# Another order of the same steps in the software pipeline of a graph stage

## The chip, the cores and the metric

The kernel runs on one core of one Trainium2 chip. The metric is the device time of one execution in microseconds. Engines: TensorE (PE in rows), VectorE (DVE), ScalarE (ACT), GpSimd (POOL), SyncE (SP, which issues transfers).

## The reference

x has 128 graphs of 128 nodes with 256 features; adj is 128 x 128 and serves all graphs. One layer is two parts, each on the whitened rows of its input and each added to it:

```
def graph_part(x):                      # on layernorm(x)
    h  = relu(layernorm(L_norm @ x @ Wc + bc))      # L_norm from adj and its largest eigenvalue
    x1 = h + x
    q, k, v = x1 @ Wq, x1 @ Wk, x1 @ Wv             # 4 heads of 64
    o  = softmax(mask(q k^T / 8, adj > 0)) v
    x2 = layernorm(x1 + o @ Wo + bo)
    return layernorm(x2 + gelu(x2 @ W1 + b1) @ W2 + b2)     # hidden width 512

def expert_part(t):                     # on layernorm of the result
    probs = softmax(t @ router.T); two best of 8 experts, weights made to sum to 1
    return t + sum(weight_e * (gelu(t @ w1[e] + b1[e]) @ w2[e] + b2[e]))
```

## The kernel before

Three stages follow each other: a preparation (weights, eigenvalue; to about 92 us), the graph stage (to about 1484 us) and the expert stage. Only the graph stage is touched.

The graph stage handles 32 groups (NG) of 4 graphs (T), 512 rows each. It is a software pipeline written out by hand: each engine has a function `tick(u)` that lists its steps in a fixed order, and `pipeline` calls it for u = 0, 1, 2, ... In it `m3 = u.back(3)` is group u - 3, so a step under `if m3.active(NG)` works for a group three ticks after that engine's tick of the group's own number. Ticks are counted by each engine for itself. The first ten ticks and the last seven are written out, the ones between are a loop. Between engines nothing but semaphores sets the order: `wait_ge(name, group.n(1))` waits until the step of that name is done for the group.

A group's path, with the engine that does it:

- x_in is loaded (SP), its statistics and the scale are taken (DVE, with a Ln and an Exp on ACT, called root), x0 is whitened (ACT).
- mix_graph on PE (L1204), a copy xps and its low half (ACT, DVE L816), then h on PE (L1238); hb: statistics, centring, scale, ReLU and sum give x1 (DVE).
- x1 is transposed (PE L1191), copied to x1s in a 16-bit high and low half (ACT L608, DVE L816); q and k (L1223), v (L1238), copied by ACT; scores in two halves (L1251).
- Each half of the scores is capped, its maximum taken (DVE), exponentials (ACT), reciprocal (DVE), normalise (POOL L499), turn_probs (PE L1257), copy pT (ACT), mix_values (PE L1266), copy oT (ACT).
- w_o (PE L1213), yb and x2 (DVE), x2's transposes (PE L1191), x2s (ACT, DVE); FFN-1 in two halves (PE L1223), GELU with a table load (ACT), FFN-2 (PE L1213).
- zb and two layer norms with the rest of the residual x_res, to which POOL has added BE3 (DVE); the rows t are whitened to row_out (ACT), transposed (PE L1191), copied; logits (PE L1274).
- The two best experts (DVE), ranks (PE L1281, L1285), slots (DVE); POOL scatters the rows to the experts' lists in DRAM (L505, eight transfers a group).

Four PSUM tensors D0 to D3 of 1024 columns are shared by all these products; a step that writes one waits for whoever read it last. Helper functions such as `transposed`, `split_cols`, `project`, `centre` and `rescale` carry one line number for all their uses.

Of the kernel before, what the change touches and what calls it, by code (L numbers as in the profile page):

```python
# [87 lines left out]
def build_program(nc, x, adj, Wc, bc, g1, be1, Wq, Wk, Wv, Wo, bo, g2, be2, W1, b1, W2, b2, g3, be3,  # L88
# [30 lines left out]
    with ctx:  # L119
# [267 lines left out]
        def _(sp):  # L387
# [76 lines left out]
        def _(pool):  # L464
# [87 lines left out]
        def _(act):  # L552
# [31 lines left out]
            def tick(u):  # L584
                m0, m1, m2, m3, m4, m5, m6 = (u.back(k) for k in (0, 1, 2, 3, 4, 5, 6))
                if m4.active(NG):
                    act.wait_ge(f1_done[0], m4.n(1))
                    gelus(D2, 0).then_inc(hid_ready[0], 1)
                    act.wait_ge(f1_done[1], m4.n(1))
                    gelus(D1, 1).then_inc(hid_ready[1], 1)  # L590
                    load_tables(EXP_LN)
                if m2.active(NG):
                    act.wait_ge(stats_step[1], m2.n(0, 3, 3))
                    act.activation(lnv[:, 1], mv[:, 1, :, 1], ACT.Ln, bias=eps[:, 0:1]).then_inc(root_step[1], 1)
                    act.wait_ge(root_step[1], m2.n(0, 2, 1))
                    act.activation(root0[:, 1], lnv[:, 1], ACT.Exp, scale=-0.5).then_inc(root_step[1], 1)
                if m3.active(NG):
                    act.wait_ge(pT_done[0], m3.n(1))
                    act.activation(flat(pT[:, 0:4]), D2[:, 0:512], ACT.Copy).then_inc(pT_ready[0], 1)
                    act.activation(flat(pT[:, 4:8]), D2[:, 512:1024], ACT.Copy).then_inc(pT_ready[0], 1)  # L600
                    act.wait_ge(nmx_ready[1], m3.n(1))
                    exps(1).then_inc(exp_done[1], 1)
                if m5.active(NG):
                    act.wait_ge(refine_step[4], m5.n(0, 5, 5))
                    whiten(row_out[:, m5.par(), :, RES:ROW1], zb, shifts[:, 4], rstd1).then_inc(r_ready, 1)
                if m2.active(NG):
                    act.wait_ge(x1T_done, m2.n(0, 2, 2))
                    act.activation(flat(x1s[:, 0]), D0[:, :], ACT.Copy, scale=1.0).then_inc(x1hi_ready, 1)  # L608
                if m3.active(NG):
                    act.wait_ge(pv_done[0], m3.n(1))  # L610
                    act.activation(oT[:, :, 0:256], D2[:, 0:512].rearrange("p (c n) -> p c n", c=KC), ACT.Copy).then_inc(oT_ready[0], 1)
                    act.wait_ge(pT_done[1], m3.n(1))
                    act.activation(flat(pT[:, 0:4]), D3[:, 0:512], ACT.Copy).then_inc(pT_ready[1], 1)
                    act.activation(flat(pT[:, 4:8]), D3[:, 512:1024], ACT.Copy).then_inc(pT_ready[1], 1)
                if m5.active(NG):
                    act.wait_ge(d_ready, m5.n(1))
                    act.activation(e_top[:, :], d_top[:, :], ACT.Exp).then_inc(e_ready, 1)
                if m1.active(NG):
                    act.wait_ge(refine_step[0], m1.n(0, 4, 4))
                    whiten(x0[:, m1.par()], x_in[:, m1.par()], shifts[:, 0], rstd[:, 0]).then_inc(x0_ready, 1)  # L620
                if m4.active(NG):
# [827 lines left out]
```

## Time and profile before

| | us |
|---|---|
| median of 3 runs | 2028.37 |
| lowest, highest | 2026.4, 2029.24 |
| the profiled execution | 2026.87 |
| its span, first to last instruction | 2025.1 |
| TensorE busy | 1827.6 (90%) |
| VectorE busy | 1668.8 (82%) |
| ScalarE busy | 1278.5 (63%) |
| GpSimd busy | 788.3 (39%) |

The shares are means over three stages with different limits. TensorE's busy time in the slices shows where it has gaps, and the granted clock (1.00 is 2.4 GHz, 0.50 is 1.2 GHz) stands beside it. Matmuls overlap, so the length of a step is the start of the next one less its own.

### The profile page before, as it was taken

Reading aid. Unit: us, or ns where it says so; the run is one execution under the profiler, and the core shown is the slowest. Engines: PE = TensorE matmul, PEld = TensorE weight load, DVE = VectorE, ACT = ScalarE, POOL = GpSimd, SP = SyncE. Lnnn points to the kernel's source line nnn. Section 1 sums busy time; section 2 is a strip of 40 time slices with the busy share of each in tenths; the row PEclk is TensorE's granted clock in tenths of the full one; section 3 lists DMA queues with packets and bytes.
Section 4 is the critical chain, followed back from the end, with each engine's and each line's share of the span. In section 5 each row is a group of like instructions: output and inputs, shape, how many; then the busy total and the mean of one; then the engine's idle time right before and its main releaser. Section 6 shows DMA issues by size and latency. Waiting matters only on the chain.

```text
span 2025.1 us, 45504 instructions
## 1 busy us (share of the span) xinstructions
PE 1827.6 (90%) x13636; PEld 1430.1 (71%) x13637; DVE 1668.8 (82%) x5312; ACT 1278.5 (63%) x3107; POOL 788.3 (39%) x665
## 2 busy tenths in 40 slices
PE   2369999999999999999999999999529999699996
PEld 1247777777777777777777777777428887588885
DVE  4358898999899999999899989987548888588886
ACT  2045777677776777677767776776316666366664
POOL 0001134323432334223432343234327666466675
PEclk9979999999999999999999999999769999899998
DMA  5701012211121112211221122111258877677773
GB/s 154 219 11 43 22 53 67 92 54 53 61 89 60 53 60 79 70 53 61 66 83 53 52 68 89 42 43 58 81 210 233 235 232 229 209 230 236 235 231 93
DMA packets 148955, 220.91 MB, mean 109 GB/s; under 512 B 20443, under 2 KB 105437, under 8 KB 148704
## 3 DMA queue, kind: packets, MB, share of 16 engines
q1 hardware_dynamic: 118624, 135.26, 24.3%
q0 software_dynamic: 30208, 84.33, 11.1%
q8 instruction: 38, 0.62, 0.1%
q14 instruction: 85, 0.70, 0.1%
HBM read 118.36 MB, written 105.35 MB: 110 GB/s over the span
## 4 chain that ended last, share of the span: by engine, by line
PE 86%; DVE 4%; SPq 2%; DMA 2%; issue 2%; ACT 1%; POOL 1%; DVEq 0%; ACTq 0%; POOLq 0%
PE D L1223 16%; PE D L1213 16%; PE D L1416 10%; PE D L1398 9%; PE D L1238 8%; PE D L1266 5%; PE D L1191 4%; PE D L1251 3%; PE D L1204 3%; PE D L1257 3%; PE D L1384 3%; PE D L1274 3%; PE D L1198 1%; SPq L408 1%; DVE st L789 1%
## 5 line engine op out<-in xcount | busy, mean ns | idle before, releaser
L499 POOL TENSOR_TENSOR prob<-prob,rinv 128x1024 f32<-128x1024 f32 x64 | 121.1, 1892 | 803.9 <-DVE rinv L881 748.9
L505 POOL DMA_INDIRECT choice_rows<-row_out,slot_now x256 | 262.7, 1026 | 216.5 <-DVE row_out L916 144.2
L1416 PE MATMUL D<-m_w,prob 128*128 x1728 | 221.1, 275 | 18.1 <-issue 12.3
L1213 PE MATMUL D<-w_f,hid 128*128 128x256 f32 x1024 | 226.2, 379 | 0.0
L1213 PEld LDWEIGHTS D<-w_f,hid 128*128 128x128 f32 x1024 | 194.6, 190 | 29.4
L1416 PEld LDWEIGHTS D<-m_w,prob 128*128 128x128 f16 x1728 | 156.6, 97 | 76.5 <-issue 48.4
L540 POOL DMA_INDIRECT partial_sums<-x,idx x144 | 165.2, 1147 | 111.1 <-DVE x L1148 69.4
L561 ACT ACTIVATE prob<-prob,nmx 128x128 f32<-128x128 f32 x512 | 197.6, 392 | 4.2 <-DVE nmx L855 3.5
L540 POOL DMA_INDIRECT out_dram<-x,idx x144 | 161.9, 1124 | 97.1 <-DVE x L1148 55.5
L694 ACT ACTIVATE prob<-D,m_b 128x256 f16<-128x256 f32 x288 | 121.0, 471 | 122.3 <-PE D L1398 122.3
L1223 PE MATMUL D<-x1s,w_qkv 128*128 128x512 f16 x768 | 178.3, 382 | 2.4 <-DVE x1s L816 2.4
L1223 PE MATMUL D<-x2s,w_f 128*128 128x512 f16 x768 | 171.6, 380 | 2.5 <-DVE x2s L816 1.9
L580 ACT ACTIVATE row_out<-zb,shifts,rstd 128x256 f32<-128x256 f32 x256 | 132.6, 591 | 12.1 <-DVE shifts L1049 8.5
L1223 PEld LDWEIGHTS D<-x2s,w_f 128*128 128x128 f16 x768 | 72.6, 98 | 92.1 <-DVE x2s L816 8.8
L1223 PEld LDWEIGHTS D<-x1s,w_qkv 128*128 128x128 f16 x768 | 73.0, 98 | 86.3 <-DVE x1s L816 2.8
L1137 DVE SCALAR_TENSOR_TENSOR x<-D,m_b 128x512 f32<-128x512 f32 x144 | 99.6, 692 | 41.0 <-issue 37.8
L1127 DVE TENSOR_TENSOR prob<-hid,prob 128x512 f16<-128x512 f32 x144 | 100.0, 695 | 26.9 <-ACT hid L694 23.0
L694 ACT ACTIVATE hid<-D,m_b 128x256 f32<-128x256 f32 x288 | 121.1, 480 | 0.0
L1213 PE MATMUL D<-w_o,oT 128*128 128x256 f32 x512 | 115.7, 379 | 0.0
L1398 PE MATMUL D<-x1s,m_w 128*128 128x256 f16 x864 | 110.1, 278 | 0.4 <-issue 0.2
L1213 PEld LDWEIGHTS D<-w_o,oT 128*128 128x128 f32 x512 | 97.3, 190 | 16.2
L1398 PE MATMUL D<-x2s,m_w 128*128 128x256 f16 x864 | 106.6, 273 | 0.3 <-issue 0.3
(249 smaller groups left out, 4296.7 us busy)
## 6 DMA issues: line engine op xcount, KB each, us to landing
row_out<-choice_rows SPq DMA_DIRECT2D x36, 516.0 KB, 4.1
x_in<-in_x_dram SPq DMA_DIRECT2D x32, 512.0 KB, 4.3
x_res<-in_x_dram SPq DMA_DIRECT2D x32, 512.0 KB, 4.9
x<-choice_rows SPq DMA_DIRECT2D x18, 516.0 KB
row_out<-choice_rows SPq DMA_DIRECT2D x36, 258.0 KB, 2.9
row_out<-partial_sums SPq DMA_DIRECT2D x36, 256.0 KB
choice_rows<-blank SPq DMA_DIRECT2D x24, 258.0 KB
x_in<-choice_rows SPq DMA_DIRECT2D x9, 516.0 KB
```

The lines of the kernel that those rows point to most:

```text
L499: return pool.tensor_tensor(prob[:, jj], prob[:, jj], rinv[:, jj].unsqueeze(2).to_broadcast([P, 8, P]), ALU.mult)
L505: pool.indirect_dma_start(out=slots[k], in_=row_out[:, g.par(), j, 0:slots[k].shape[1]], in_offset=None, out_offset=bass.IndirectOffsetOnA ...
L540: pool.indirect_dma_start(out=(partial, out_rows)[k], in_=y_out[b.off % NY][:, j, :], in_offset=None, out_offset=bass.IndirectOffsetOnAxis ...
L561: last = act.activation(prob[:, jj, i], prob[:, jj, i], ACT.Exp, bias=nmx[:, jj, i:i + 1], scale=float(1 / np.sqrt(HD)), accum_out=rsum[:, ...
L580: last = act.activation(dst[:, j], src[:, j], ACT.Identity, bias=shift[:, j:j + 1], scale=scale[:, j:j + 1])
L694: last = act.activation(dst[:, m, 0:BLK], D1[:, b.par() * 512 + m * BLK:b.par() * 512 + (m + 1) * BLK], ACT.Gelu, bias=m_b1[:, ds(e * KC + ...
L1213: last = pe.matmul(bank[:, j * D:(j + 1) * D], lhs[:, c, j * P:(j + 1) * P], w[:, c], start=False, stop=(j % 2 == 1 and c == chunks - 1))
L1223: last = pe.matmul(bank[:, m * GT:(m + 1) * GT], w[:, a, c, col + m * P:col + (m + 1) * P], parts[:, b, c], start=(n == 0), stop=(n == len ...
L1238: last = pe.matmul(bank[:, j * D:(j + 1) * D], parts[:, b, c, j * P:(j + 1) * P], w[:, a, c], start=(bias is None and n == 0), stop=(end a ...
L1266: last = pe.matmul(bank[r * HD:(r + 1) * HD, col:col + P], v[:, g.par(), 2 * jj + j, h * HD:(h + 1) * HD], pT[:, r * 4 + j * 2 + m], start ...
L1398: last = pe.matmul(D1[:, b.par() * 512 + m * BLK:b.par() * 512 + (m + 1) * BLK], m_w1[:, ds(e * ES + (a * KC + c) * D + m * P, P)], tS[b.p ...
L1416: last = pe.matmul(D2[:, b.par() * 512 + j * D:b.par() * 512 + (j + 1) * D], hS[:, b.par(), p, c, j * P:(j + 1) * P], m_w2[:, ds(e * ES + ...
```

## The change

Every engine's `tick` of the graph stage is rewritten. The instructions of a group are the same, one for one; their order within a tick, the tick of many steps and the PSUM tensor of most products differ. By TensorE's own ticks:

| step | before | after |
|---|---|---|
| mix_graph, h | 1 | 0 |
| x1's transposes | 1 | 1 |
| q, k, v, both scores, turn_probs of half 0 | 2 | 1 |
| mix_values 0 and 1, turn_probs of half 1 | 3 | 2 |
| w_o | 3 | 3 |
| x2's transposes | 3 | 4 |
| FFN-1, FFN-2 | 3 | 5 |
| t's transposes | 4 | 6 |
| logits | 4 | 7 |
| ranks | 5 | 7 |

x2's transposes are issued in two halves apart from each other. The new order on TensorE, whole:

```diff
+                m0, m1, m2, m3, m4, m5, m6, m7 = (u.back(k) for k in (0, 1, 2, 3, 4, 5, 6, 7))
+                if m7.active(NG):
+                    if m6.active(NG):
+                        pe.wait_ge(zb_ready, m6.n(0, 2, 2))
+                    pe.wait_ge(tT_ready, m7.n(1))
+                    logits(D1[:, 0:512]).then_inc(lg_done, 1)
+                    if m7.active(NG):
+                        pass
+                    elif m5.active(NG):
+                        pe.wait_ge(x2lo_ready, m5.n(1))
+                    project(D0, oT, w_o, KC, BIAS_O).then_inc(wo_done, 1)
+                        pe.wait_ge(pT_ready[0], m2.n(0, 2, 2))
+                    split_cols(D3, w_f1, 0, x2s).then_inc(f1_done[0], 1)
+                    if m7.active(NG):
+                        pe.wait_ge(lg_ready, m7.n(1))
+                if m2.active(NG):
+                    if m5.active(NG):
+                        pe.wait_ge(hid_ready[0], m5.n(1))
+                    pe.wait_ge(pT_ready[0], m2.n(0, 2, 2))
+                    mix_values(m2, D3[:, 0:512], 0).then_inc(pv_done[0], 1)
+                if m0.active(NG):
+                    pe.wait_ge(x0_ready, m0.n(1))
+                    mix_graph(D2, x0[:, m0.par()]).then_inc(xp_done, 1)
+                if m7.active(NG):
+                    if m5.active(NG):
+                        pe.wait_ge(hid_ready[0], m5.n(1))
+                    pe.wait_ge(picked_ready, m7.n(1))
+                    ranks(D3[:, 512:1024]).then_inc(rank_done, 1)
+                if m1.active(NG):
+                    pe.wait_ge(x1lo_ready, m1.n(1))
+                    split_cols(D0, w_qkv[:, 0], 0, x1s).then_inc(q_done, 1)
+                    if m5.active(NG):
+                        pe.wait_ge(hid_ready[1], m5.n(1))
+                    split_cols(D1, w_qkv[:, 1], 0, x1s).then_inc(k_done, 1)
+                if m4.active(NG):
+                    if m1.active(NG):
+                        pe.wait_ge(q_ready, m1.n(1))
+                    transposed(x2[:, m4.par()], D0, HALVES[0]).then_inc(x2T_done, 1)
+                if m2.active(NG):
+                    if m0.active(NG):
+                        pe.wait_ge(xplo_ready, m0.n(1))
+                    pe.wait_ge(prob_ready[1], m2.n(1))
+                    turn_probs(D2, 1).then_inc(pT_done[1], 1)
+                if m1.active(NG):
+                    pe.wait_ge(k_ready, m1.n(1))
+                    scores(D1, 0).then_inc(sc_done[0], 1)
+                    if m7.active(NG):
+                        pe.wait_ge(count_ready, m7.n(1))
+                    scores(D3, 1).then_inc(sc_done[1], 1)
+                if m4.active(NG):
+                    transposed(x2[:, m4.par()], D0, HALVES[1]).then_inc(x2T_done, 1)
+                if m0.active(NG):
+                    if m2.active(NG):
+                        pe.wait_ge(pT_ready[1], m2.n(0, 2, 2))
+                    pe.wait_ge(xplo_ready, m0.n(1))
+                    split_rows(D2, w_c, xps).then_inc(h_done, 1)
+                if m5.active(NG):
+                    if m1.active(NG):
+                        pe.wait_ge(sc_capped[0], m1.n(1))
+                    pe.wait_ge(hid_ready[1], m5.n(1))
+                    project(D1, hid, w_f2, HC, BIAS_2).then_inc(f2_done, 1)
+                if m1.active(NG):
+                    pe.wait_ge(sc_capped[1], m1.n(1))
+                    split_rows(D3, w_qkv[:, 2], x1s).then_inc(v_done, 1)
+                if m6.active(NG):
+                    if m4.active(NG):
+                        pe.wait_ge(x2lo_ready, m4.n(1))
+                    pe.wait_ge(t_ready, m6.n(1))
+                    transposed(row_out[:, m6.par()], D0, ALL).then_inc(tT_done, 1)
+                if m2.active(NG):
+                    if m0.active(NG):
+                        pe.wait_ge(hb_ready, m0.n(0, 2, 2))
+                    mix_values(m2, D2[:, 0:512], 1).then_inc(pv_done[1], 1)
+                if m1.active(NG):
+                    pe.wait_ge(v_ready, m1.n(1))
+                    pe.wait_ge(prob_ready[0], m1.n(1))
+                    turn_probs(D3, 0).then_inc(pT_done[0], 1)
```

ScalarE: k is copied right behind q, and the whitening of row_out waits for the scatters of two groups back under other names of ticks:

```diff
+                if m2.active(NG):
+                    act.wait_ge(q_done, m2.n(1))
+                    act.activation(flat(qT[:, :, :]), D0[:, :], ACT.Copy, scale=1 / WS).then_inc(q_ready, 1)
+                    act.wait_ge(k_done, m2.n(1))
+                    act.activation(flat(kT[:, :, :]), D1[:, :], ACT.Copy, scale=1 / WS).then_inc(k_ready, 1)
...
+                    if m9.active(NG):
+                        act.wait_ge(scattered[m9.par()], m9.same_done(128))
+                    whiten(row_out[:, m7.par(), :, 0:D], zb, shifts[:, 4], rstd[:, 4]).then_inc(t_ready, 1)
```

The rest of ScalarE's new order in one tick is: copy xps; roots 2 and 4; copies of q and k; pT of half 1; Ln 0; x2s; row_out (t); root 0; exponentials of half 0; row_out (residual); v; copy of t; oT of half 1; root 3; pT of half 0, first part; root 1; pT, second part; x0; exponentials of half 1; GELU 0; x1s; GELU 1 and the table back; oT of half 0; the weights' Exp.

VectorE's new order in one tick is: statistics 0; cap and maximum of half 0; cap of half 1; hb and its statistics, with the reciprocal of half 0 between; maximum of half 1; low half of x2; zb and statistics 3, with aggregate 1 and the rest of root 0 between; x2; centring of hb; copy of the logits; centring of zb; two best; rescale of hb; yb; x1 in two halves; one-hot; reciprocal of half 1; picked; rescale of zb; statistics 2, the low half of x1, statistics 4; weights; low half of xps; positions and slots, with the end of roots 4 and 2 between; centring of yb.

POOL and SP, whole:

```diff
             def tick(u):
-                m3, m4, m6 = (u.back(k) for k in (3, 4, 6))
-                if m3.active(NG):
-                    pool.wait_ge(rinv_ready[0], m3.n(1))
-                    normalise(0).then_inc(prob_ready[0], 1)
-                if m6.active(NG):
-                    own_wait(pool, const_ready, (weights_ready, m6.n(1)))
-                    scatter(m6, 0)
-                if m3.active(NG):
-                    pool.wait_ge(rinv_ready[1], m3.n(1))
-                    normalise(1).then_inc(prob_ready[1], 1)
-                if m4.active(NG):
-                    pool.wait_ge(xres_loaded, m4.n(1, 16))
-                    pool.tensor_tensor(x_res[:, :, :], x_res[:, :, :], rows[:, BE3].unsqueeze(1).to_broadcast([P, T, D]), ALU.add).then_inc(xres_ready, 1)
+                m0, m3, m5, m6 = (u.back(k) for k in (0, 3, 5, 6))
                 if m6.active(NG):
                     scatter(m6, 1)
                     scatter(m6, 2)
+                if m0.active(NG):
+                    pool.wait_ge(rinv_ready[0], m0.n(1))
+                    normalise(0).then_inc(prob_ready[0], 1)
+                if m6.active(NG):
                     scatter(m6, 3)
+                if m0.active(NG):
+                    pool.wait_ge(rinv_ready[1], m0.n(1))
+                    normalise(1).then_inc(prob_ready[1], 1)
+                if m5.active(NG):
+                    own_wait(pool, const_ready, (slot_ready, m5.n(1)))
+                    scatter(m5, 0)
+                if m3.active(NG):
+                    pool.wait_ge(xres_loaded, m3.n(1, 16))
+                    pool.tensor_tensor(x_res[:, :, :], x_res[:, :, :], rows[:, BE3].unsqueeze(1).to_broadcast([P, T, D]), ALU.add).then_inc(xres_ready, 1)
 
...
             def tick(u):
-                m1, m3, m5, m6 = (u.back(k) for k in (1, 3, 5, 6))
-                if m1.active(NG):
-                    if m3.active(NG):
-                        sp.wait_ge(x0_ready, m3.n(1))
-                    sp.dma_start(x_in[:, m1.par()], x_v[:, ds(m1.n(0, T), T), :]).then_inc(x_loaded[m1.par()], 16)
-                if m5.active(NG):
-                    if m6.active(NG):
-                        sp.wait_ge(xn_ready, m6.n(0, 2, 2))
-                    sp.dma_start(x_res[:, :, :], x_v[:, ds(m5.n(0, T), T), :]).then_inc(xres_loaded, 16)
+                m0, m2, m6, m7 = (u.back(k) for k in (0, 2, 6, 7))
+                if m0.active(NG):
+                    row = m0.n(0, T)
+                    if m2.active(NG):
+                        own_wait(sp, const_ready, (stats_step[0], m2.n(0, 2, 1)), (x0_ready, m2.n(1)))
+                    sp.dma_start(x_in[:, m0.par()], x_v[:, ds(row, T), :]).then_inc(x_loaded[m0.par()], 16)
+                if m6.active(NG):
+                    row = m6.n(0, T)
+                    if m7.active(NG):
+                        sp.wait_ge(xn_ready, m7.n(0, 2, 2))
+                    sp.dma_start(x_res[:, :, :], x_v[:, ds(row, T), :]).then_inc(xres_loaded, 16)
 
```

## Rows read from the trace of the kernel before

**Rows 1.** Windows: us range, length, busy time (x instructions) by engine, granted clock, DMA share, GB/s.
```profile
92.65:188.00 95.35, 71.43 (x468) 53.57 (x468) 59.00 (x157) 42.62 (x114) 9.89 (x5) 0.87 0.07 23
351.90:1331.70 979.80, 979.34 (x7122) 757.84 (x7121) 897.38 (x3234) 709.99 (x1774) 339.96 (x263) 1.00 0.21 65
1376.00:1469.50 93.50, 67.62 (x443) 51.01 (x441) 57.24 (x255) 45.71 (x105) 38.02 (x34) 0.86 0.22 74
```
**Rows 2.** Waits of PE, 200 to 1300 us: total us, times, longest us.
```profile
PE D L1223 <- DVE x2s L816: 0.4, 1, 0.4
```
**Rows 3.** Timeline of PE, one tick: start us, us, engine, line, op, out<-in, shapes, xcount.
```profile
1331.70 1.04 PE L1191 MATMUL D<-ident,x 128*128 128x128 f32 x8
...
1335.11 2.76 PE L1223 MATMUL D<-x1s,w_qkv 128*128 128x512 f16 x12
1337.81 1.58 PE L1266 MATMUL D<-pT,v 128*64 128x128 f32 x16
1339.32 2.05 PE L1204 MATMUL D<-LT,x 128*128 128x128 f32 x16
1341.21 0.59 PE L1198 MATMUL D<-bias_h,spread_h 128*128 128x512 f16 x2
...
1345.09 2.75 PE L1223 MATMUL D<-x1s,w_qkv 128*128 128x512 f16 x12
...
1357.53 5.35 PE L1223 MATMUL D<-x2s,w_f 128*128 128x512 f16 x24
1362.72 1.85 PE L1274 MATMUL D<-w_r,tT 128*128 128x8 f32 x16
...
1365.33 0.59 PE L1198 MATMUL D<-bias_h,spread_h 128*128 128x512 f16 x2
...
1372.67 1.04 PE L1191 MATMUL D<-ident,x 128*128 128x128 f32 x8
```
**Rows 4.** Timeline of PE, fill and drain: first, third and last q; last ranks.
```profile
115.30 4.58 PE L1223 MATMUL D<-x1s,w_qkv 128*128 128x512 f16 x12 [2.38 <-DVE x1s L816]
...
188.05 2.76 PE L1223 MATMUL D<-x1s,w_qkv 128*128 128x512 f16 x12
...
1376.08 2.76 PE L1223 MATMUL D<-x1s,w_qkv 128*128 128x512 f16 x12
...
1468.96 0.20 PE L1281 MATMUL D<-picked,before_h 128*128 128x16 f16 x1 [2.69 <-DVE picked L837]
```
**Rows 5.** Timeline of POOL and DVE, middle: a normalise, the centring of hb and of zb.
```profile
788.15 1.89 POOL L499 TENSOR_TENSOR prob<-prob,rinv 128x1024 f32<-128x1024 f32 x1 [19.25 <-DVE rinv L881]
...
788.62 2.90 DVE L801 SCALAR_TENSOR_TENSOR hb<-hb,mv,rows 128x256 f32<-128x256 f32 x4
...
805.12 1.67 DVE L801 SCALAR_TENSOR_TENSOR zb<-zb,mv,rows 128x256 f32<-128x256 f32 x4
```
**Rows 6.** Timeline of PE (k, v, scores) and ACT (copy of k, table load, GELUs), middle.
```profile
771.56 2.75 PE L1223 MATMUL D<-x1s,w_qkv 128*128 128x512 f16 x12
774.15 2.78 PE L1238 MATMUL D<-w_qkv,x1s 128*128 128x256 f16 x24
...
776.86 1.16 PE L1251 MATMUL D<-kT,qT 64*128 64x128 f32 x16
...
774.35 1.03 ACT L644 ACTIVATE kT<-D 128x1024 f32<-128x1024 f32 x1 [2.40 <-PE D L1223]
...
787.00 1.28 ACT L568 ACT_TABLE_LOAD   x1
788.29 2.42 ACT L568 ACTIVATE hid<-D,f_b 128x512 f32<-128x512 f32 x4
```
**Rows 7.** Timeline of DVE: capped scores and x1 in the fill, last zb.
```profile
128.02 1.23 DVE L1059 TENSOR_TENSOR prob<-D,cap 128x1024 f32<-128x1024 f32 x1 [3.54 <-PE D L1251]
...
142.59 0.69 DVE L935 SCALAR_TENSOR_TENSOR x<-hb,x 128x512 f32<-128x512 f32 x1
...
1447.21 0.69 DVE L955 TENSOR_TENSOR zb<-D,x 128x512 f32<-128x512 f32 x1 [5.87 <-PE D L1213]
```

More of the change, by code:

```diff
@@ L841, in tick @@
             def tick(u):
[L842 to L846 removed]
+                m0, m1, m2, m3, m4, m5, m6, m7 = (u.back(k) for k in (0, 1, 2, 3, 4, 5, 6, 7))
+                if m0.active(NG):
+                    dve.wait_ge(x_loaded[m0.par()], m0.same_done(16))
+                    stats(m0, 0, x_in[:, m0.par()], ALL).then_inc(stats_step[0], 1)
+                    own_wait(dve, const_ready, (stats_step[0], m0.n(0, 2, 1)))
+                    aggregate(0).then_inc(stats_step[0], 1)
@@ new lines, in tick @@
+                if m1.active(NG):
+                    dve.wait_ge(refine_step[1], m1.n(0, 3, 2))
+                    dve.scalar_tensor_tensor(out=rstd[:, 1], in0=nt[:, 1], scalar=1.5, in1=root0[:, 1],
+                                                 op0=ALU.add, op1=ALU.mult).then_inc(refine_step[1], 1)
+                if m6.active(NG):
+                    centre(3, zb, zb, G3).then_inc(centred[3], 1)
+                if m7.active(NG):
+                    own_wait(dve, const_ready, (lg_ready, m7.n(1)))
+                    best().then_inc(top_ready, 1)
+                    own_wait(dve, const_ready, (top_ready, m7.n(1)))
+                    best_index().then_inc(topi_ready, 1)
@@ new lines, in tick @@
+                if m6.active(NG):
+                    dve.wait_ge(refine_step[3], m6.n(0, 3, 2))
+                    dve.scalar_tensor_tensor(out=rstd[:, 3], in0=nt[:, 3], scalar=1.5, in1=root0[:, 3],
+                                                 op0=ALU.add, op1=ALU.mult).then_inc(refine_step[3], 1)
+                if m2.active(NG):
+                    dve.wait_ge(exp_done[1], m2.n(1))
+                    dve.reciprocal(rinv[:, 1], rsum[:, 1]).then_inc(rinv_ready[1], 1)
+                if m7.active(NG):
+                    dve.wait_ge(oneh_ready, m7.n(1))
+                    pick().then_inc(picked_ready, 1)
@@ new lines, in tick @@
+                if m6.active(NG):
+                    dve.wait_ge(refine_step[3], m6.n(0, 3, 3))
+                    dve.wait_ge(xres_ready, m6.n(1))
+                    rescale(3, zb, zb, lambda j: x_res[:, j], HALVES[0]).then_inc(xn_ready, 1)
+                    rescale(3, zb, zb, lambda j: x_res[:, j], HALVES[1]).then_inc(xn_ready, 1)
+                if m3.active(NG):
+                    stats(m3, 2, yb, HALVES[0]).then_inc(stats_step[2], 1)
+                if m1.active(NG):
+                    dve.wait_ge(x1hi_ready, m1.n(1))
+                    low(D0, x1s).then_inc(x1lo_ready, 1)
@@ new lines, in tick @@
+                if m7.active(NG):
+                    dve.wait_ge(weight_step, m7.n(0, 2, 1))
+                    dve.reciprocal(row_out[:, m7.par(), :, W1C], row_out[:, m7.par(), :, W2C]).then_inc(weight_step, 1)
+                    dve.tensor_scalar(row_out[:, m7.par(), :, ID], row_out[:, m7.par(), :, ID], float(2 * GT), None, ALU.add)
+                if m0.active(NG):
+                    dve.wait_ge(xphi_ready, m0.n(1))
+                    low(D2, xps).then_inc(xplo_ready, 1)
+                if m7.active(NG):
+                    dve.wait_ge(weight_step, m7.n(0, 2, 2))
+                    dve.tensor_tensor(row_out[:, m7.par(), :, W2C], e_top[:, :], row_out[:, m7.par(), :, W1C], ALU.mult).then_inc(weights_ready, 1)
@@ L1289, in tick @@
             def tick(u):
-                m1, m2, m3, m4, m5 = (u.back(k) for k in (1, 2, 3, 4, 5))
-                if m3.active(NG):
-                    pe.wait_ge(pT_ready[0], m3.n(0, 2, 2))
-                    mix_values(m3, D2[:, 0:512], 0).then_inc(pv_done[0], 1)
-                    pe.wait_ge(prob_ready[1], m3.n(1))
-                    turn_probs(D3, 1).then_inc(pT_done[1], 1)
-                if m2.active(NG):
-                    pe.wait_ge(x1lo_ready, m2.n(1))
-                    split_cols(D0, w_qkv[:, 0], 0, x1s).then_inc(q_done, 1)
```

584 lines of the change are left out of this document (240 added, 344 removed).

## The prediction

> **What bounds the kernel now.** I read the page's slices first: TensorE stands at nine tenths or more through the graph stage, TensorE and the other engines fall off at its two ends, then the expert stage follows, which the change does not touch. The windows by stage put numbers on it [rows 1]: in the middle (351.9 to 1331.7 us) TensorE is busy 979.34 of 979.80 us at granted clock 1.00, VectorE 897.38; before it, from the first mix_graph, TensorE is busy 71.43 of 95.35 us at clock 0.87, and at the end 67.62 of 93.50 at 0.86. The waits confirm the middle: one wait of 0.4 us in 1100 us [rows 2]. The timeline gives the period: transposes of x1 start at 1331.70 and 1372.67, so a group costs 40.97 us of back-to-back matrix work [rows 3]. The change adds and drops no instruction, so in the middle it can only lose, unless TensorE's steps get shorter by their neighbours. What can be won lies at the two ends. The stage's matrix work is 32 x 40.97 = 1311 us; from the first mix_graph at 92.65 to the last ranks at 1468.96 [rows 1, 4] pass 1376.3, so 65 us are fill and drain.
>
> **The change, part by part.**
>
> *Ticks.* On TensorE a group now takes ticks 0 to 7 instead of 1 to 5: mix_graph and h in 0; x1's transposes, q, k, scores, v, first turn_probs in 1; values and second turn_probs in 2; w_o in 3; x2's transposes in 4; both FFN products in 5; t's transposes in 6; logits and ranks in 7. Before, w_o, x2, FFN and the values shared one tick. Early ticks therefore become shorter, and late ones more numerous.
>
> *Middle.* I lay the new TensorE order out with the step lengths of [rows 3] (v and scores of [rows 6]), logits at 0: w_o 1.7, FFN-1 5.6, x1's transposes 10.8, first values 11.7, mix_graph 13.25, q 15.5, k 18.2, half of x2's transposes 20.8, turn_probs 21.25, scores 22.2, h 24.9, FFN-2 27.6 to 35.1, v 34.9, t 37.6, values 38.6, turn_probs 40.1, end 41. Then each wait is set against it.
> VectorE: zb needs FFN-2, so 35.1; 20 steps later (four aggregates, eight centre/rescale pieces at 0.4, eight more after the logits copy at 1.9) x1's first half is ready at 8.3, 2.4 before its transposes. The second normalise on POOL starts at 9.4, just when rescale of zb starts. Before, the same normalise stretched the centring of hb to 2.90 us, where the same four pieces on zb took 1.67 [rows 5]; I move this 1.25 us to the rescale. Stats, then the low part of x1 (1.2) end at 14.65, so q has 0.85 to spare. The tick's rest ends at 22.1; scores are capped from 23.9; the reciprocal waits for the exponentials until 31.4; the low part of x2 ends at 34.3, 0.8 before zb. VectorE's busy time, 897.38 / 23.9 ticks = 37.5 us, leaves 3.4 per tick, which these waits use up.
> ScalarE: after k it copies k in 1.03, begun 0.04 behind k's last matmul [rows 6]. Before, the v product (2.71) hid that; now half an x2 transpose and a turn_probs (1.36), to which k's last matmul adds 0.16 of its own: 0.09 to spare. I take zero; the bounds are -0.3 us per tick (the third rival) and +0.3 (ScalarE late by the Ln and the root that now stand ahead of the copies). First GELU results: FFN-1's half ends at 8.35, table load 1.28, two of the four GELUs of 2.42 [rows 6], so 10.9, and the values follow at 11.7.
> Waits added: TensorE's wait for q's copy before x2's transposes has turn_probs and scores queued behind it; the copy is done at 19.5, needed at 20.8. ScalarE's wait for `scattered` two groups back has a tick to spare. SP's wait for the statistics joins one for x0 that comes later. SP issues x_in before x_res, as before; x_res needs the old rescale (12.7), and POOL adds BE3 at 24 in no hurry. POOL's new order puts four scatters before the first normalise, done 33.8, needed at 40.1. PSUM banks dealt anew cost what these waits cost: nothing. Price of the middle: 0.
>
> *Fill.* An early tick is one loop: q 2.6, k 2.6, copy of k 1.2, scores 1.2, VectorE's string from capped scores to x1, x1's transposes 0.95, values 1.51, mix_graph 1.89. The string ran from 128.02 to 142.59, 14.6 us [rows 7], and w_o's sum before x1 adds some 0.4. Sum 27. So: first q at 115.4 (before 115.30 [rows 4]: x0 is ready 1.2 us sooner, no statistics of the next group in front, but a mix_graph now stands before q), then ticks of 26.3, 27.0 and 27.6; 30.8 with FFN-1 (5.19, of which w_o and the string hide 2); 38.1 with FFN-2 (7.34; TensorE's own work is 40.97 less 1.0 and 2.06); 39 with t's transposes. The q of the seventh group falls at 115.4 + 188.8 = 304.2. Before, the third q starts at 188.05 [rows 4] and all later ones 40.97 apart: seventh at 351.9. Gain 47.7. Before, the first q took 4.58 us in the fill, against 2.76 in the middle [rows 3, 4], the granted clock being 0.87 over that stretch. After a gap of 4 us before the second x1 transposes the lower level may hold for three steps (4.4 us at most added): I take 2. Bounds of the gain: 38 (FFN-1 shows whole, clock low twice, 0.5 more a tick) to 50.
>
> *Drain.* From the last q, before: 1376.08 to the ranks at 1468.96, 92.9 us [rows 4]. After: rest of its tick 22.9 (less mix_graph and h); next tick 24.5, which is matrix work (two values 3.0, turn_probs 0.9, w_o 3.9, FFN-1 5.2, FFN-2 7.3, logits 1.7, transposes 1.9, ranks 0.4) and 0.2 of wait; then without values 20.6; then two ticks of 17.8, each a loop: copy of t 1.15, logits 1.7, half of FFN-1 2.6, its end, table load and four GELUs 3.9, FFN-2 7.3, t 1.0. Last string: from FFN-2's end to the ranks it was 1447.21 to 1468.96, 21.8 [rows 4, 7]; the logits copy of the group before now stands ahead of zb's centring, +1.9, and 0.9 of it overlaps: 22.8. Sum 126.4, loss 33.5. Bounds 28 (one loop hidden) to 40 (waits of 1 us in each of six ticks). The scatters behind it are the same eight.
>
> *Sum.* -47.7 + 2 + 33.5 = -12.2 us. The profiled execution, 2026.87 with a span of 2025.1, becomes 2014.7 with 2012.9. The median shown, 2028.37, lies 1.5 above it: 2016.
>
> One rule speaks against the change. SBUF — State Buffer ("SBUF: two separate sides", the Trainium skill) says that GpSimd and a VectorE operation with two SBUF inputs take one port pair in turn, each for a whole instruction. The trace agrees: the centring gained 1.23 us, about what was left of the normalise when it began [rows 5]. By the rule every rescale under a normalise is pushed back whole, as I priced it; were it a mere sharing, q would have more to spare. It feeds the first rival.
>
> **Rivals.**
> 1. *VectorE becomes the bound (slower).* Place: zb to the low part of x1, for which q waits. It decides when this string grows by more than 0.85 us. For: a second block of 1.25 to 1.9 us (x_res's addition or the other normalise on centring or rescale) would exceed it, and VectorE has only 0.8 us left before zb [rows 1, 5]. Against: in my order these two run beside capping, maxima and PSUM subtractions. Price: with the second block at 1.7, 0.85 us in some 25 ticks is 21 us: 2016 + 21 = 2037.
> 2. *The fill does not shorten.* If early ticks hang on something I don't see, say the low clock or scatters, and run at 33 instead of 27, three ticks give back 18, some of which the loaded ticks absorb: 12 us, 2028. For: the before's fill has TensorE at 0.87. Against: its gaps end on VectorE's string, which is in the loop.
> 3. *TensorE's steps shorten.* q before 32-bit values takes 2.70, k before 16-bit v 2.59 [rows 3, 6]. The order before has seven changes between 16 and 32 bits each way in a tick, the new one five: 0.1 to 0.3 us a tick, 8 us in all: 2008.
>
> **How the numbers follow.** Forecast 0.62, its own range 2010 to 2023 from the bounds of fill and drain (-22 to +2, its ends unlikely together). Rival 1 0.13, rival 2 0.12, rival 3 0.13. What this kernel's measurement can tell from no change is about 0.2%, 4 us. Faster: forecast and rival 3, 0.75; same: rival 2, 0.12; slower: rival 1, 0.13. The range takes in rival 3 and most of rival 2: 2005 to 2028.
>
> **What would show it.** In the profile after: x1's transposes 40.97 apart in the middle and no TensorE wait there; a rescale of zb stretched to about 3 us and the centring of hb at 1.6; the seventh q near 306; the last q near 1330 and the last ranks near 1456.5, the expert stage after that as long as before. Wrong would be a TensorE wait on x1s or on kT in every tick, early ticks over 30 us, or ticks of the drain over 25 once the values are done.

## The result, and the profile after

The changed kernel takes 2004.18 us (2002.67 to 2006.88, 4 runs), the kernel before 2027.38 beside it: ratio 0.9891, interval [0.9869, 0.9914]. The forecast was 2016.0 in a range of 2005 to 2028. Its direction was right; the median lies 11.8 us under it and 0.8 under the range's low end (the ratio put on the 2028.37 that the forecast set out from gives 2006.3, inside). The profiled execution took 2006.88 with a span of 2005.1, against 2026.87 and 2025.1: 20.0 us less, which the stages below account for.

The windows of the changed kernel, by stage: range, length, busy time of PE, PEld, DVE, ACT, POOL (instructions), granted clock, DMA share, GB/s. They answer to [rows 1].
```profile
91.00:188.00 97.00, 75.73 (x545) 58.57 (x546) 65.25 (x184) 47.73 (x136) 9.48 (x5) 0.88 0.07 23
308.40:1281.20 972.80, 972.80 (x7159) 761.41 (x7156) 907.74 (x3241) 704.27 (x1777) 335.38 (x264) 1.00 0.18 65
1321.00:1451.00 130.00, 111.58 (x703) 84.92 (x704) 93.35 (x444) 76.62 (x163) 62.71 (x55) 0.90 0.26 93
```
In the middle TensorE never idles: busy 972.80 of 972.80 us at clock 1.00, and its list of waits from 350 to 1250 us is empty, where before there was one of 0.4 us [rows 2]. The fill ends earlier (the seventh q at 308.44, before 351.92, so 43.5 us gained, 1.7 of them ahead of the first mix_graph, which starts at 90.98 and not at 92.65 [rows 1]), the drain is longer (130 us from the last q, before 92.9: 37.0 lost), as forecast. What was not forecast stands in the second line: the 24 ticks from 308.44 to 1281.23 take 972.8 us, so a group costs 40.53 us and not 40.97. From the seventh q to the last pass 1012.6 us instead of 1024.2, 11.6 less: 10.4 in these 24 ticks, and 1.2 in the one that follows them, which takes 39.8 us because the stage has no further group, so that no mix_graph (1.89) stands in it, and q waits 1.01 us. From the last ranks to the end another 1.9 us go (0.9 ahead of the expert stage, 1.0 in it). Sum: -43.5 - 11.6 + 37.0 - 1.9 = -20.0, the span's difference.

The timeline of TensorE over one tick of the changed kernel (start, duration, operation; the tick starts with q and k together). It answers to [rows 3, 6]. The listing of TensorE's order in the section on the change has the added lines only; x1's transposes and the second half of FFN-1 are lines of both kernels and stand ahead of the first mix_values.
```profile
308.44 5.34 PE L1232 MATMUL D<-x1s,w_qkv 128*128 128x512 f16 x24
313.61 0.60 PE L1200 MATMUL D<-ident,x 128*128 128x128 f32 x4
314.05 1.04 PE L1266 MATMUL D<-ident,prob 128*128 128x128 f32 x8
315.02 2.06 PE L1260 MATMUL D<-kT,qT 64*128 64x128 f32 x32
317.00 0.66 PE L1200 MATMUL D<-ident,x 128*128 128x128 f32 x4
...
327.45 2.78 PE L1247 MATMUL D<-w_qkv,x1s 128*128 128x256 f16 x24
330.07 1.04 PE L1200 MATMUL D<-ident,row_out 128*128 128x128 f32 x8
...
348.97 5.34 PE L1232 MATMUL D<-x1s,w_qkv 128*128 128x512 f16 x24
```
A step's cost is read from its start to the next start, since a duration contains the overlap with what follows. Both halves of the scores now stand together and take 315.02 to 317.00, 1.98 us; before, one half stood between v and h and took 1.10, the other between t's transposes and FFN-1 and took 1.18, together 0.30 more. q and k take 5.17 (2.70 and 2.59 before), v 2.62 (2.71). Against that the transposes of x2, cut in two, take 0.44 and 0.50 (0.87 before). No instruction is gone; the same ones are shorter beside other neighbours.

### The profile page after: what moved, and what is told of

The parts are those of the page before. It is cut to its first block, busy times and chain, and to the rows that moved or that the text cites. A ratio compares the mean times of both kernels' runs of the same rounds, so it can differ in the third digit from the quotient of the medians.

```text
span 2005.1 us, 45778 instructions
## 1 busy us (share of the span) xinstructions
PE 1817.9 (91%) x13636; PEld 1431.4 (71%) x13637; DVE 1676.8 (84%) x5312; ACT 1270.2 (63%) x3107; POOL 776.7 (39%) x665
## 4 chain that ended last, share of the span: by engine, by line
PE 85%; DVE 4%; SPq 3%; DMA 2%; issue 2%; ACT 1%; POOL 1%; DVEq 0%; ACTq 0%; POOLq 0%
PE D L1232 16%; PE D L1222 16%; PE D L1437 10%; PE D L1419 9%; PE D L1247 8%; PE D L1275 5%; PE D L1200 4%; PE D L1213 3%; PE D L1260 3%; PE D L1405 3%; PE D L1266 3%; PE D L1283 3%; PE D L1207 1%; SPq L408 1%; DMA hid<-in_L_ffn_w_dram 1%
## 5 line engine op out<-in xcount | busy, mean ns | idle before, releaser
L507 POOL DMA_INDIRECT choice_rows<-row_out,slot_now x256 | 250.8, 980 | 362.5 <-DVE row_out L1069 298.5
L1232 PE MATMUL D<-x1s,w_qkv 128*128 128x512 f16 x768 | 171.3, 379 | 1.0 <-DVE x1s L825 1.0
L1136 DVE TENSOR_TENSOR prob<-hid,prob 128x512 f16<-128x512 f32 x144 | 100.2, 696 | 26.8 <-ACT hid L703 22.9
L635 ACT ACTIVATE v<-D 128x1024 f32<-128x1024 f32 x32 | 32.8, 1025 | 128.2 <-PE D L1247 128.2
```

The source lines that it names most:

```text
L507: pool.indirect_dma_start(out=slots[k], in_=row_out[:, g.par(), j, 0:slots[k].shape[1]], in_offset=None, out_offset=bass.IndirectOffsetOnA ...
L1232: last = pe.matmul(bank[:, m * GT:(m + 1) * GT], w[:, a, c, col + m * P:col + (m + 1) * P], parts[:, b, c], start=(n == 0), stop=(n == len ...
```

## The experiments

Every kernel but e3 is the changed one with edits (e9 has none); the diffs show their gist, waits and helper lines are left out. The runs stood on four chips; on one of them the changed kernel itself took 2003.0 again (e9), with a ratio of 0.9905 [0.9888, 0.9921], and the kernel before took 2022.64 to 2024.26 on the chips of all runs but e3 and e4. The first mix_graph of executions that have no edit ahead of it starts between 88.2 and 91.0 us, so stages are counted from it.

### Where the 0.43 us of a tick come from

**e1: the scores apart again.**
```diff
 scores(D1, 0)
-scores(D3, 1)
 transposed(x2, D0, HALVES[1])
+scores(D3, 1)
```


> The changed kernel with half of x2's transposes put between the two halves of the scores; every instruction and wait is otherwise the same. Theory A (a step's length hangs on its neighbours; the scores side by side take 1.98 us where apart they took 1.10 and 1.18): the period in the middle goes from 40.53 back up by 0.2 to 0.35 us, to 40.75 to 40.9, some 6 to 10 us in all, about 2012. Theory B (the shorter period comes from the waits or the banks, not from neighbours): the period stays at 40.53 within 0.05 and the time at 2004.

Measured: 2008.45 us, ratio 0.9928 [0.9912, 0.9945], period 40.84, 0.31 longer. TensorE's timeline of this kernel:
```profile
721.97 1.16 PE L1260 MATMUL D<-kT,qT 64*128 64x128 f32 x16
723.07 0.66 PE L1200 MATMUL D<-ident,x 128*128 128x128 f32 x4
723.65 1.16 PE L1260 MATMUL D<-kT,qT 64*128 64x128 f32 x16
724.75 2.79 PE L1247 MATMUL D<-w_c,xps 128*128 128x256 f16 x24
```
Each half takes 1.10 us again, start to start, as the first did before the change [rows 6], 0.22 more in all, and the transposes that now part them take 0.58 instead of 0.50. Neither banks nor waits were changed. So the greater part of the 0.43 is shown to come from the order: score products (64 rows on the input side) are shorter in one string than in two with 128-row products between. All products that changed places here are 32-bit, so changes between 16 and 32 bits are not what costs. The period carries this; in the total, e1's interval overlaps that of e9.

**e2: both halves of x2's transposes together.** (e1's counterpart: a boundary less.)
```diff
 transposed(x2, D0, HALVES[0])
+transposed(x2, D0, HALVES[1])
 ...
-transposed(x2, D0, HALVES[1])
```


> The changed kernel with both halves of x2's transposes side by side, ahead of the second turn_probs. Theory A (neighbours): apart the halves take 0.44 and 0.50, together 0.87 or 0.94, and k's copy gets 0.45 us more cover: the period falls by 0.05 to 0.15 us, 1.5 to 4 us in all, about 2001. Theory B: no change of the period. If h, which then comes half a step sooner, waits for pT, the period grows instead.

Measured: 2001.81 us, ratio 0.9899 [0.9883, 0.9916], period 40.49. The period falls by 0.04 and not by 0.05 to 0.15; in the total the two kernels can't be told apart. This one boundary less is worth little. What makes q, k and v 0.21 us shorter was not tried by itself and stays open.

**e5: 1.14 us more ahead of q.** VectorE makes the low half of x1 a second time, into a spare tile.
```diff
 dve.wait_ge(x1hi_ready, m1.n(1))
+dve.tensor_tensor(spare, D0, flat(x1s[:, 0]), ALU.subtract)
 low(D0, x1s).then_inc(x1lo_ready, 1)
```


> The changed kernel with one more VectorE subtraction of 1024 columns (1.14 us, its result unused) just ahead of the low half of x1. Theory A (the string from zb to the low half of x1 had 0.78 us to spare before q in the changed kernel's middle): q waits 0.36 us in each tick, the period goes to 40.89, in all 25 x 0.36 = 9 us in the middle and up to 1.1 in each of some ten ticks at the ends: 2015 to 2022. Theory B (VectorE's idle time of 2.1 us a tick is free): no wait of TensorE and 2004 to 2010. Theory C (VectorE is already the bound): the period grows by the whole 1.14, 2004 + 36 = 2040.

Measured: 2017.69 us, ratio 0.9970 [0.9958, 0.9983], period 40.88, 0.35 longer. VectorE and TensorE in this kernel, then its list of TensorE's waits from 350 to 1250 us (total, times, longest):
```profile
715.81 1.20 DVE L1003 TENSOR_TENSOR spare<-D,x1s 128x1024 f16<-128x1024 f32 x1
716.93 1.21 DVE L826 TENSOR_TENSOR x1s<-D,x1s 128x1024 f16<-128x1024 f32 x1
...
718.20 5.35 PE L1234 MATMUL D<-x1s,w_qkv 128*128 128x512 f16 x24 [0.18 <-DVE x1s L826]
```
```profile
PE D L1234 <- DVE x1s L826: 4.3, 23, 0.3
```
Of the 1.14 us added, 0.78 vanished and 0.35 came out of the tick. (The row gives 0.18 of idle time; start to start, the ranks' last product and q stand 0.43 us apart and not 0.10, 0.33 more.) The slack of q in the changed kernel is thus 0.78 us, where 0.85 was forecast: the string was near to becoming the bound, and did not become it.

### Fixed gain or gain per group

**e3 and e4: before and after with 16 of the 32 groups.**
```diff
-NG = NB // T
+NG = NB // T // 2
```


> The kernel before with 16 of the 32 groups (64 of the 128 graphs; the other half of the output is left out, and the expert stage has 72 blocks for each choice instead of 136). Theory A (a fixed part at fill and drain, and 0.43 us for each group in the middle): span = the same fill and drain, 16 x 40.97 = 655.5 us less in the graph stage. From the first mix_graph to the last ranks 1376.6 - 655.5 = 721.1 us.

> The changed kernel with 16 of the 32 groups (64 of the 128 graphs; the other half of the output is left out, and the expert stage has 72 blocks for each choice instead of 136). From the first mix_graph to the last ranks, Theory A: 1360.2 - 16 x 40.53 = 711.7 us, which is 9.4 less than the kernel before with 16 groups, where with 32 it is 16.4 less: 0.43 for each group left out. Theory B (the gain lies all at the two ends): the difference stays at 16. Theory C (it lies all in the middle): it falls to 8.

Measured in one execution each: first mix_graph to last ranks 723.2 us before (89.58 to 812.8) and 711.6 after (88.2 to 799.84), so 11.6 us gained with 16 groups, against 16.4 with 32 (1376.6 and 1360.2, counted to the same product of the last ranks). The difference, 4.8 in 16 groups, is 0.30 a group; the periods of the two kernels, 40.97 and 40.53, give 0.43 or 7.0. So the gain has a part that grows with the groups and a fixed one, as theory A says, 2 us off in the sizes, which two single executions don't settle.

### The clock in the fill

TensorE at the start of the changed kernel; it answers to [rows 4]. Bracketed is the idle time ahead and what ended it.
```profile
90.98 3.75 PE L1213 MATMUL D<-LT,x 128*128 128x128 f32 x16 [21.41 <-ACT x L583]
109.51 1.97 PE L1200 MATMUL D<-ident,x 128*128 128x128 f32 x8 [8.24 <-DVE x L973]
111.27 3.62 PE L1213 MATMUL D<-LT,x 128*128 128x128 f32 x16
```
Windows of the same kernel (columns as above; the granted clock is third from the end):
```profile
90.90:94.80 3.90, 3.75 (x16) 3.48 (x16) 0.00 (x0) 0.03 (x1) 0.00 (x0) 1.00 0.47 134
109.50:114.60 5.10, 5.09 (x24) 5.10 (x25) 1.78 (x2) 1.02 (x1) 0.00 (x0) 0.50 0.18 64
```
Steps behind an idle stretch take nearly twice as long as in the middle: mix_graph 3.75 and 3.62 against 2.05, transposes 1.97 against 1.04. From 109.5 to 114.6, over the transposes and the second mix_graph, the granted clock is 0.50, the lower of its two levels (1.2 instead of 2.4 GHz). Over the first mix_graph the window shows 1.00, although it is as slow: that one is not explained by the granted clock, and why it is slow stays open.

**e6: idle products into the gaps of the fill.**
```diff
+idle_mm(D3, 54)   # ahead of the first tick
+idle_mm(D3, 32)   # second tick, ahead of x1's transposes
+idle_mm(D1, 14)   # third tick, ahead of x1's transposes
```


> The changed kernel with matrix products that nobody reads put into TensorE's gaps of the fill: 54 of 512 columns ahead of the first mix_graph, 32 ahead of the first x1 transposes, 14 ahead of the second. Theory A (part of the fill is TensorE at the lower granted clock after its gaps: 3.75 us for the first mix_graph against 2.05, 4.16 for the first h against 2.79, 1.97 for x1's transposes against 1.04, 3.62 for the second mix_graph): the first mix_graph takes 2.05, the second q starts 4 to 8 us sooner than 142.06, and the time falls by as much, 1996 to 2000. Theory B (the fill is VectorE's string, the clock is hidden): second q within 1.5 us of 142.06, time 2004. If the idle products run past x0 at 91, the fill grows.

Measured: 1999.37 us, ratio 0.9885 [0.9869, 0.9902]; granted clock 0.97 from 89.4 to 188 us. TensorE in this kernel:
```profile
89.45 2.05 PE L1213 MATMUL D<-LT,x 128*128 128x128 f32 x16 [1.83 <-ACT x L583]
...
106.32 1.26 PE L1200 MATMUL D<-ident,x 128*128 128x128 f32 x8 [1.08 <-DVE x L973]
```
First mix_graph to seventh q is 212.77 us, against 217.46 (after) and 216.42 (e9). In all six traces of kernels that have no edit in the fill the stretch is 214.95 to 218.75, so the slow steps that e6 removes cost the fill 2 to 6 us, some 4 in the mean; slow ones are left (the first h takes 4.20 as before). The prediction had allowed 2, for one place.

### The late ticks of the drain

The drain's two ticks that have no w_o take 19.75 us each (logits at 1389.83, 1409.58, 1429.34) and not 17.8. TensorE in the changed kernel, from the last q:
```profile
1321.05 5.35 PE L1232 MATMUL D<-x1s,w_qkv 128*128 128x512 f16 x24 [1.01 <-DVE x1s L825]
...
1373.53 5.34 PE L1232 MATMUL D<-x2s,w_f 128*128 128x512 f16 x24
...
1389.83 1.92 PE L1283 MATMUL D<-w_r,tT 128*128 128x8 f32 x16 [1.20 <-ACT tT L638]
1391.61 7.03 PE L1232 MATMUL D<-x2s,w_f 128*128 128x512 f16 x24
...
1411.36 7.03 PE L1232 MATMUL D<-x2s,w_f 128*128 128x512 f16 x24
...
1441.86 1.97 PE L1200 MATMUL D<-ident,row_out 128*128 128x128 f32 x8 [6.30 <-ACT row_out L583]
1444.95 3.58 PE L1283 MATMUL D<-w_r,tT 128*128 128x8 f32 x16 [1.11 <-ACT tT L638]
1450.90 0.20 PE L1290 MATMUL D<-picked,before_h 128*128 128x16 f16 x1 [2.37 <-DVE picked L846]
```
The same FFN-1 that takes 5.34 us at 1373.53 takes 7.03 twice. Windows of the same kernel over the logits and FFN-1 behind them:
```profile
1389.50:1391.60 2.10, 1.77 (x16) 1.80 (x17) 2.00 (x10) 0.83 (x4) 1.75 (x2) 1.00 0.34 126
1391.60:1398.60 7.00, 7.00 (x31) 2.88 (x31) 6.88 (x37) 2.41 (x3) 4.05 (x4) 0.76 0.37 135
```
The clock is full over the logits and 0.76 over FFN-1: it falls while TensorE is busy, behind a gap of 1.2 us and the logits of eight columns.

**e7: the gap filled.** Four idle products between t's transposes and the logits, 22 ahead of the last transposes, and 120 ahead of the expert stage.
```diff
+if u.reg is None and u.off >= NG + 3: idle_mm(D2, 4)
 logits(D1)
 ...
+if u.off == NG + 5: idle_mm(D2, 22)
 transposed(row_out, D0, ALL)
```


> The changed kernel with matrix products that nobody reads in TensorE's gaps of the drain: four of 512 columns ahead of the logits in each of the last four ticks, 22 ahead of the last t transposes, 120 between the last ranks and the expert stage. Theory A (in the drain the lower granted clock stretches what follows a gap: FFN-1 takes 6.9 us in two late ticks against 5.2, the last t transposes 1.97 against 1.04, the last logits 3.58 against 1.85): the two ticks go from 19.75 to 18.0, the last string loses up to 2.7, the expert stage's first blocks up to 2: 5 to 8 us, about 1997 beside 2004. Theory B (these ticks are the loop of copy, logits, GELU and FFN-2, the clock is hidden): within 1.5 us of the changed kernel.

Measured: 2003.56 us, ratio 0.9904 [0.9884, 0.9925]. TensorE in this kernel:
```profile
1387.19 1.03 PE L1301 MATMUL D<-w_qkv 128*128 128x512 f16 x4
1388.56 1.92 PE L1283 MATMUL D<-w_r,tT 128*128 128x8 f32 x16 [0.34 <-ACT tT L638]
1390.34 7.03 PE L1232 MATMUL D<-x2s,w_f 128*128 128x512 f16 x24
...
1440.99 1.04 PE L1200 MATMUL D<-ident,row_out 128*128 128x128 f32 x8
```
The last transposes are at full clock, and last q to last ranks falls from 130.1 (e9) to 128.3 (from here on counted to the last of the ranks' products on before_h, 0.26 us behind the first). FFN-1 stays at 7.03 with the gap ahead of the logits cut to 0.34: my theory that the gap alone lowers its clock failed. The products ahead of the expert stage brought nothing (35.4 us from the ranks to its first product with weights, 35.0 in e9). In the total this kernel and e9 can't be told apart.

**e11: idle products behind the logits instead,** where other ticks have w_o.
```diff
 logits(D1)
+if u.reg is None and NG + 3 <= u.off <= NG + 4: idle_mm(D2, 8)
 split_cols(D3, w_f1, 0, x2s)
```


> Edit: eight idle products of 512 columns (some 1.7 us) between the logits and FFN-1 in the two late ticks that have no w_o, in the place that w_o has in other ticks. Theory A (FFN-1 stands at clock 0.75 because the logits are directly ahead): FFN-1 takes 5.34 again, the ticks keep their 19.75 within 0.3, last q to last ranks 130. Theory B (low there whatever stands ahead): FFN-1 stays at 7.0, ticks of 21.4, last q to last ranks 133.

Measured in one execution: 2007.03 us, last q to last ranks 132.3. TensorE in this kernel:
```profile
1386.72 2.06 PE L1283 MATMUL D<-w_r,tT 128*128 128x8 f32 x16 [1.21 <-ACT tT L638]
1388.63 3.43 PE L1301 MATMUL D<-w_qkv 128*128 128x512 f16 x8
1391.90 5.34 PE L1232 MATMUL D<-x2s,w_f 128*128 128x512 f16 x24
...
1409.97 1.89 PE L1301 MATMUL D<-w_qkv 128*128 128x512 f16 x8
1411.69 5.34 PE L1232 MATMUL D<-x2s,w_f 128*128 128x512 f16 x24
```
FFN-1 is at 5.34 both times. In the first tick the low clock falls on the idle products instead (3.43 against 1.89), and the tick takes 21.5; in the second it does not fall, and the tick keeps 19.8 with products in it. So the low clock is not tied to FFN-1, and theory B's stretch that is low whatever stands ahead is refuted; where it fell, it fell on what stood behind the logits. The 132.3 us lie between A's 130 and B's 133.

**e10: half of FFN-1 ahead of the logits,** under ScalarE's copy of t.
```diff
+if late:
+    split_cols(D3, w_f1, 0, x2s)
 logits(D1)
 ...
-split_cols(D3, w_f1, 0, x2s)
+if not late: split_cols(D3, w_f1, 0, x2s)
```


> Edit: in the two late ticks that have no w_o, the first half of FFN-1 (bank D3) is issued ahead of the logits instead of behind them, so that it stands beside ScalarE's copy of t. Theory A (the granted clock of FFN-1 falls to 0.75 there because only the eight-column logits stand ahead of it): the first half takes 2.6 us again, the second half, which still follows the logits, 2.6 to 3.5; each of the two ticks gets 2.7 to 4.4 shorter by the order and the clock together, last q to last ranks 121 to 125 us instead of 130. Theory B (the clock is low in that stretch whatever stands ahead): both halves 3.5, ticks shorter by 1.8 from the order alone, 126.5. Theory C (the GELUs wait for the statistics of zb and the table anyway): the ticks stay at 19.75, 130.

Measured: 2003.25 us, ratio 0.9898 [0.9882, 0.9915]; last q to last ranks 128.7, between B and C. TensorE and ScalarE in this kernel:
```profile
1386.16 2.75 PE L1232 MATMUL D<-x2s,w_f 128*128 128x512 f16 x12
1388.76 1.85 PE L1283 MATMUL D<-w_r,tT 128*128 128x8 f32 x16
1390.89 2.76 PE L1232 MATMUL D<-x2s,w_f 128*128 128x512 f16 x12 [0.29 <-DVE lg L945]
...
1418.52 4.04 ACT L583 ACTIVATE row_out<-zb,shifts,rstd 128x256 f32<-128x256 f32 x8 [2.50 <-DMA choice_rows<-row_out,slot_now]
1424.01 3.58 PE L1283 MATMUL D<-w_r,tT 128*128 128x8 f32 x16 [2.27 <-DVE zb L905]
```
Both halves run at full clock, and the last FFN-2 begins 94.0 us after the last q instead of 98.7: 4.7 gained, between A (5.4 at least) and B (3.6). But 3.3 of it is lost behind that. The scatters of two groups back now end last: ScalarE waits 2.50 us for them before it writes the rows of t, TensorE and VectorE behind it, and after that idle time the logits are at low clock (3.58). The greater part of the gain turned into a wait for DMA.

### All together

**e8: e2, e6 and e7 in one,** with eight idle products in the fill's third x1 transposes besides.
```diff
 # e2 + e6 + e7
+if u.off == 3: idle_mm(D1, 8)   # ahead of x1's transposes
```


> Everything that helped or should help, together: the changed kernel with both x2 halves side by side, the idle products in the fill (and eight more ahead of the third x1 transposes) and those in the drain. If the gains are independent they add up: about 1.5 us (period 40.49 for 40.53), 4.7 in the fill, one more at the third transposes, 5 to 8 in the drain: 12 to 15 us under the changed kernel on the same chip. If a warmer fill only moves the wait to VectorE, or the drain's idle products delay the logits, 4 to 8.

**e9: the changed kernel again, beside it.** Unedited.

> The changed kernel itself, to stand beside the others on the same chip: 0.989 of the kernel before, and 40.53 us a tick in the middle.

Measured: e8 1997.06 us, ratio 0.9868 [0.9851, 0.9884]; e9 2003.0. Six us under the changed kernel, half of what was expected: fill 3.8 us shorter (212.61), drain 3.0 (127.1), but 37.7 us from the ranks to the expert stage where e9 has 35.0; on that stretch's chain the two transfers choice_rows<-blank and row_out<-choice_rows take 5.00 and 4.97 us in e8, 2.98 and 4.39 in e9, which makes up 2.6 of the 2.7. Why they do isn't shown.

This kernel has e7's products in both late ticks, and FFN-1 behind them differs:
```profile
1384.78 7.03 PE L1232 MATMUL D<-x2s,w_f 128*128 128x512 f16 x24
...
1402.76 1.92 PE L1283 MATMUL D<-w_r,tT 128*128 128x8 f32 x16 [0.34 <-ACT tT L638]
1404.53 5.34 PE L1232 MATMUL D<-x2s,w_f 128*128 128x512 f16 x24
...
1420.82 1.92 PE L1283 MATMUL D<-w_r,tT 128*128 128x8 f32 x16 [0.34 <-ACT tT L638]
```
With the same steps directly ahead, the clock falls in the first tick and not in the second. So what stands directly ahead does not settle it alone. The second tick also shows what the clock costs: with FFN-1 at 5.34 it takes 18.1 us, not 19.75.

**e12: e8 without idle products ahead of the expert stage and of the two late logits, with e10's order.**
```diff
 # e2 + e6 + e8's line + e10
+if u.off >= NG + 5: idle_mm(D2, 4)    # ahead of the last logits
+if u.off == NG + 5: idle_mm(D2, 22)   # ahead of the last transposes
```


> Edit: e8 (x2 halves together, idle products in the fill's first three ticks and before the last string) without idle products ahead of the logits of the two late ticks and without those ahead of the expert stage, and with FFN-1's first half ahead of the logits there as in e10. If the gains add (theory A): fill 4 us shorter than the changed kernel, drain 7 to 10 shorter, 1990 to 1993 where the changed kernel would be 2003. If the drain's gain is theory B's: 1994 to 1996. If it is none: 1997.

Measured: 1994.67 us (1991.52 to 1997.26), ratio 0.9854 [0.9837, 0.987], beside e10's 2003.25 on the same chip. First mix_graph to seventh q 209.7 (2.9 under e8, which has the same edits in the fill: so much differs between two executions), last q to last ranks 126.5 (3.6 under e9, not 7 to 10), ranks to expert stage 36.1. It beats both kernels; its interval overlaps that of e8.

## Why the prediction was right, and where it was off

*Middle, priced 0, measured -11.6 us.* This is the term that was mis-sized: 10.4 of it are the shorter ticks, 1.2 the last one, which was priced as a full tick though it has no mix_graph. The profiled execution was forecast at 2014.7 and took 2006.88, 7.8 us less, which this term more than covers; the other 4.0 of the 11.8 lie between executions and medians (I set the median 1.5 above the profiled one, it was 2.7 below; 0.2 is rounding). I had the mechanism as rival 3, 0.1 to 0.3 us a tick, and gave it 0.13: the order's neighbours are worth 0.43, above the bound, and e1 shows 0.31 of it for the scores alone. I had looked at changes between 16 and 32 bits; the larger effect was between score products of 64 rows and their neighbours, so rival 3 was right in kind and not in its reason.

*The wait that did not come.* The walk through the engines' orders held: no wait of TensorE in the middle; q's slack 0.78 for 0.85, VectorE's wait for FFN-2 0.70 for 0.8. The shift of the contention is in VectorE's and GpSimd's timeline of the changed kernel, to be read against [rows 5]:
```profile
332.82 1.67 DVE L810 SCALAR_TENSOR_TENSOR hb<-hb,mv,rows 128x256 f32<-128x256 f32 x4
...
343.04 3.37 DVE L817 SCALAR_TENSOR_TENSOR zb<-zb,rstd,x_res 128x256 f32<-128x256 f32 x4
343.05 1.89 POOL L501 TENSOR_TENSOR prob<-prob,rinv 128x1024 f32<-128x1024 f32 x1 [14.21 <-DVE rinv L989]
346.99 1.20 DVE L825 TENSOR_TENSOR x1s<-D,x1s 128x1024 f16<-128x1024 f32 x1
```
The centring of hb is free of it (1.67 for 2.90), and the rescale of zb beside the normalise takes 3.37, 1.7 more than the 1.65 to 1.67 of the others, about the normalise's whole 1.89. SBUF — State Buffer ("SBUF: two separate sides", the Trainium skill) says that the two take the port pair in turn; the trace agrees. The low half of x1 ends at 348.19, q starts at 348.97. Rival 1, VectorE as the bound, thus did not occur, and e5 shows its price once the slack is used up: 1.14 us more, 0.35 us a tick, 15 us in all against e9, which ran on another chip.

*Fill, forecast -45.7 with the clock's allowance, measured -43.5.* Ticks of 27.4, 29.2, 28.1, 30.7, 37.7 and 40.7, from the starts of q at 114.68, 142.06, 171.30, 199.43, 230.09, 267.74 and 308.44, for 26.3, 27.0, 27.6, 30.8, 38.1 and 39. The first q came 0.7 sooner than forecast. The first three ticks are 3.8 us over, where 2 were allowed for the low clock: that allowance was too small (in e12, with products in the gaps of all three, they take 25.9, 27.7 and 28.1, 3.1 less). The sixth tick's 1.7 is something else: the sum priced it with t's transposes, but the first logits and ranks stand in it too (2.06 by the prediction's own steps):
```profile
292.95 1.85 PE L1283 MATMUL D<-w_r,tT 128*128 128x8 f32 x16
```
With the fill warmed (e6) it takes 40.74 all the same. Rival 2 (early ticks of 33) is refuted.

*Drain, forecast +33.5, measured +37.0.* In the prediction's own pieces: last q to the next logits 22.5 for 22.9, the tick behind it 24.3 for 24.5, the next up to the end of t's transposes 20.8 for 20.6, then 19.75 and 19.76 for 17.8 each, the last string 22.8 as forecast. The loaded ticks agree, and the two short ones carry the whole error, 3.9 us. My loop for them was right but priced FFN-1's two halves at full clock; 1.7 us of each excess is FFN-1 at clock 0.76: in e8's second late tick FFN-1 is at full clock, and the tick takes 18.1. What lowers the clock there is known in part only: e10 kept it up by another order, e7 did not, and in e8 and e11 two ticks with the same steps directly ahead went different ways. I had read the low clock of [rows 1] as a trait of gaps that I need only count at the fill.

*Sum.* The errors of fill and drain (+2.2 and +3.5) and of the rest (-1.9) came to +3.8 us; the middle took 11.6 the other way.

## What to carry over

When a reorder leaves an engine saturated, price its steps anew by their neighbours, start to start, before writing zero: here 0.43 us in 41, over the groups, was half of the 20.0 us. When a pipeline is made deeper, its cost is a few short ticks at the end, and here they ran partly at the lower clock; price them with steps from a stretch at the lower clock too. And a string shortened ahead of a buffer's release can hand its gain to the transfer that frees that buffer, as in e10: look up that transfer's end first.

## What the runs showed that was not expected

- Score products of 64 rows: 32 in one string take 1.98 us, in two strings between 128-row products 1.10 and 1.18 (before) or 1.10 and 1.10 (e1, with a period 0.31 us longer).
- The granted clock fell to 0.76 over FFN-1 with TensorE busy throughout, behind logits of eight columns at clock 1.00. Filling the gap ahead of the logits with 1.03 us of products did not prevent it (e7); with half of FFN-1, 2.75 us, there the other half ran at full clock both times (e10). In the tick before, where no gap stands ahead of the logits and w_o behind them, it did not fall. Why it fell in one tick of e8 and of e11 and not in the next stays open.
- Idle products ahead of a gap of 1.8 us kept the first mix_graph at 2.05 us instead of 3.75 (e6), although the granted clock over the slow one reads 1.00.
